# Fused pre-LN graph attention: head 2 of each group transposed by VectorE instead of TensorE, with a new slot schedule

## The edit

Head 2 joins heads 0 and 1 in the block transposes of VectorE for the first 28 slots; in the last four slots TensorE still transposes all heads. Each of the 16 moves per pair of slots then carries 96 KB instead of 64 KB. The room in SBUF comes from elsewhere: q and k keep two units instead of three, the transposed copy of TensorE's heads holds one head instead of two, and the attention output of a batch is written over the layer-normed rows of the same batch, which now have a place for each batch. The slots of the projections, of the layer norm of the second batch, of the output weights and of the attention's high and low parts are chosen anew, and the second adjacency matrix and Wo are loaded one slot earlier. Wv is staged where the moved blocks of odd pairs land.

```diff
 PARTS = 3
-QK_SLOTS = 3
-WORK_AT = {0: ("q", 1), 1: ("k", 1), 2: ("v", 2), 3: ("v", 3), 4: ("q", 2), 5: ("k", 2), 6: ("q", 3),
-           7: ("k", 3), 10: ("q", 4), 11: ("k", 4), 12: ("v", 4), 13: ("v", 5), 15: ("v", 6), 16: ("v", 7),
-           17: ("q", 5), 18: ("k", 5), 19: ("q", 6), 20: ("k", 6), 21: ("q", 7), 22: ("k", 7), 24: ("o", 0),
+QK_SLOTS = 2
+WORK_AT = {0: ("q", 1), 1: ("k", 1), 2: ("v", 2), 3: ("v", 3), 4: ("q", 2), 5: ("k", 2), 7: ("q", 3),
+           8: ("k", 3), 9: ("v", 4), 10: ("v", 5), 11: ("q", 4), 12: ("k", 4), 13: ("v", 6), 15: ("q", 5),
+           16: ("k", 5), 17: ("v", 7), 19: ("q", 6), 20: ("k", 6), 21: ("o", 0), 23: ("q", 7), 24: ("k", 7),
            25: ("o", 1), 27: ("o", 2), 28: ("o", 3), 29: ("p", 0), 30: ("p", 1), 31: ("p", 2)}
...
 BLOCK_SLOTS = SLOTS - 4
-BLOCK_HEADS = (0, 1)
-SIDE_AT = {2: [("v", 0)], 3: [("v", 1)], 8: [("h", 4), ("h", 5)], 9: [("h", 6), ("h", 7)]}
+BLOCK_HEADS = (0, 1, 2)
+SIDE_AT = {2: [("v", 0)], 3: [("v", 1)], 5: [("h", 4)], 6: [("h", 5)], 7: [("h", 6)], 8: [("h", 7)]}
+def act_copies(n):
+    return (3,) if n < BLOCK_SLOTS else (2, 3)
+def act_copied_by(n, j):
+    return sum(len(act_copies(m)) for m in range(n)) + act_copies(n).index(j) + 1
...
 def ring_order():
     order = []
     for n in range(SLOTS):
         if n > 0:
-            order += [("T", n - 1, j) for j in (2, 3)]
+            order += [("T", n - 1, j) for j in act_copies(n - 1)]
...
-ACT_COPIES = (2, 3)
 VECTOR_COPIES = (0, 1)
-OUTPUT_WEIGHTS_AT = {20: 0, 21: 1, 22: 2, 23: 3}
+OUTPUT_WEIGHTS_AT = {18: (0, 1), 19: (2,), 20: (3,)}
+ATTENTION_AT = {9: 0, 12: 1, 16: 2, 20: 3, 24: 4, 28: 5}
 RESIDUAL_AT = {9: 0, 10: 1, 12: 2, 13: 3}
 LAST_RESIDUAL_AT = {26: 0, 27: 1, 28: 2, 29: 3}
-STATS_AT = {4: (0, 1), 5: (2, 3)}
-APPLY_AT = {6: (0, 1), 7: (2, 3)}
+STATS_AT = {2: (0, 1), 3: (2, 3)}
+APPLY_AT = {4: (0, 1), 5: (2, 3)}
...
-        h_hi = sb("h_hi", [P, C, S], F32R)
-        h_lo = sb("h_lo", [P, C, S], F32R)
+        h_hi = [sb(f"h{b}_hi", [P, C, S], F32R) for b in range(B)]
+        h_lo = [sb(f"h{b}_lo", [P, C, S], F32R) for b in range(B)]
...
-        probs_t = sb("probs_t", [P, 2, 2, T, 2 * P], F32)
-        blocks_t = sb("blocks_t", [P, 2, T, 2, T, 2, DH], F32)
-        blocks = sb("blocks", [P, 2, T, 2, T, 2, DH], F32)
+        probs_t = sb("probs_t", [P, 2, T, 2 * P], F32)
+        blocks_t = sb("blocks_t", [P, 2, T, 2, T, len(BLOCK_HEADS), DH], F32)
+        blocks = sb("blocks", [P, 2, T, 2, T, len(BLOCK_HEADS), DH], F32)
-        attn_hi = sb("attn_hi", [P, G, S], F32R)
-        attn_lo = sb("attn_lo", [P, G, S], F32R)
...
         def attn_parts(b):
-            return (h_hi, h_lo) if b == B - 1 else (attn_hi, attn_lo)
+            return h_hi[b], h_lo[b]
...
             if name == "v":
-                return probs_t[:, 1, :, :, :].rearrange("p a t n -> p (a t n)").rearrange("p (c n) -> p c n", c=C)
+                return blocks_t[:, 1, :, :, :, :, :].rearrange("p a s y h i -> p (a s y h i)")[:, 0:C * D].rearrange(
+                    "p (c n) -> p c n", c=C)
...
             for n in range(BLOCK_SLOTS):
-                if n == 16:
+                if n == 9:
+                    sp.wait_ge(ring_full, ring_number(("h", 7)) + 1)
+                    load_adj(1)
+                if n == 15:
                     sp.wait_ge(mask_ready, 2 * T)
                     sp.dma_start(staged("o"), Wo.rearrange("(c p) n -> p c n", p=P)).then_inc(w_in["o"], DMA)
+                if n == 3:
+                    sp.wait_ge(w_split["v"], SPLITS["v"])
                 if n % 2 == 1:
                     pair = n // 2
                     sp.wait_ge(blocks_ready, len(BLOCK_HEADS) * (n + 1))
...
                     load_residual(0)
-                if n == 10:
-                    sp.wait_ge(ring_full, ring_number(("h", 7)) + 1)
-                    load_adj(1)
...
-            def attention_tail(u):
+            def attention_bias(u):
                 g = u % G
                 pool.wait_ge(attn_scaled, u + 1)
                 pool.tensor_scalar(attn[:, u % 2, :], attn[:, u % 2, :], bias["v"][:, g:g + 1], None,
                                    ALU.add).then_inc(attn_biased, 1)
+            def attention_lo(u):
+                g = u % G
                 pool.wait_ge(attn_hi_ready, u + 1)
                 hi, lo = attn_parts(u // G)
                 pool.tensor_tensor(lo[:, g, :], attn[:, u % 2, :], hi[:, g, :], ALU.subtract).then_inc(attn_ready, 1)
...
-                if n in OUTPUT_WEIGHTS_AT:
-                    c = OUTPUT_WEIGHTS_AT[n]
+                for c in OUTPUT_WEIGHTS_AT.get(n, ()):
                     pool.wait_ge(w_in["o"], DMA)
                     pool.wait_ge(work_full, WORK.index(("v", 7)) + 1)
                     pool.tensor_copy(w_hi["o"][:, c, :], staged("o")[:, c, :]).then_inc(output_hi_done, 1)
                     pool.wait_ge(output_hi_done, c + 1)
                     pool.tensor_tensor(w_lo["o"][:, c, :], staged("o")[:, c, :], w_hi["o"][:, c, :],
                                        ALU.subtract).then_inc(w_split["o"], 1)
+                if n in ATTENTION_AT:
+                    attention_lo(ATTENTION_AT[n])
...
                     copy_v(nth, ring_bank_of(item))
                 if kind == "h":
-                    act.wait_ge(work_full, WORK.index(("k", 3)) + 1)
                     rows_hi(nth, ring_bank_of(item))
...
             def attention_hi(u):
-                if u == G:
-                    act.wait_ge(work_full, WORK.index(("k", 7)) + 1)
+                if u % G == 0:
+                    act.wait_ge(work_full, WORK.index(("k", u + G - 1)) + 1)
                 act.wait_ge(attn_biased, u + 1)
                 act.copy(attn_parts(u // G)[0][:, u % G, :], attn[:, u % 2, :]).then_inc(attn_hi_ready, 1)
...
-                if n > 0:
+                if n > BLOCK_SLOTS:
                     copy_transposed(n - 1, 2)
                 exponential(n, 0)
...
-                if n >= 8 and n % 4 == 0:
-                    attention_hi((n - 8) // 4)
+                if n in ATTENTION_AT:
+                    attention_hi(ATTENTION_AT[n])
                 exponential(n, 3)
...
             for n in range(SLOTS):
                 maximum(n, 0)
                 maximum(n, 1)
+                maximum(n, 2)
+                maximum(n, 3)
                 for kind, nth in SIDE_AT.get(n, []):
                     if kind == "h":
                         rows_lo(nth, ring_bank_of((kind, nth)))
-                maximum(n, 2)
...
             for n in range(SLOTS):
                 scores(n)
+                if n > BLOCK_SLOTS:
+                    transpose_probs(n - 1, 2)
                 if n > 0:
-                    transpose_probs(n - 1, 2)
                     transpose_probs(n - 1, 3)
```

More of the change, by code:

```diff
@@ L186, in emptied @@
                 _, n, j = item
-                if j in ACT_COPIES:
-                    return act_copied, n * len(ACT_COPIES) + ACT_COPIES.index(j) + 1
+                if j in act_copies(n):
+                    return act_copied, act_copied_by(n, j)
                 return vector_copied, (n - BLOCK_SLOTS) * len(VECTOR_COPIES) + VECTOR_COPIES.index(j) + 1
@@ L224, in last_blocks_t @@
             return blocks_t[:, pair % 2, :, :, :, :, :].rearrange("p a s y h i -> p (a s y h i)").rearrange(
-                "p (j c n) -> p j c n", j=2, c=T)[:, j, :, :]
+                "p (j c n) -> p j c n", j=len(BLOCK_HEADS), c=T)[:, j, :, :]
         def staged(name):
@@ L373, in _ @@
                     work(WORK_AT[n - 1])
-                if n == 6:
+                if n == 4:
                     pool.wait_ge(ln_step, 2 * (2 * T + 1))
@@ L380, in _ @@
                 if n >= 7 and n % T == 3:
-                    attention_tail((n - 7) // T)
+                    attention_bias((n - 7) // T)
                 if n in RESIDUAL_AT:
                     residual_bias(0, RESIDUAL_AT[n], res_in, res_ready)
-                if n in OUTPUT_WEIGHTS_AT:
-                    c = OUTPUT_WEIGHTS_AT[n]
+                for c in OUTPUT_WEIGHTS_AT.get(n, ()):
                     pool.wait_ge(w_in["o"], DMA)
@@ L395, in _ @@
             work(WORK_AT[SLOTS - 1])
+            attention_lo(UNITS - 2)
         @block.scalar
@@ L412, in rows_hi @@
                 cols = slice((nth % T) * P, (nth % T + 1) * P)
-                act.activation(h_hi[:, :, cols], from_[:, :].rearrange("p (c n) -> p c n", c=C),
+                act.activation(h_hi[nth // T][:, :, cols], from_[:, :].rearrange("p (c n) -> p c n", c=C),
                                ACT.Relu).then_inc(h_hi_ready, 1)
@@ L461, in copy_transposed @@
                 item = ("T", n, j)
-                if n == 2 and j == ACT_COPIES[0]:
-                    act.wait_ge(w_split["v"], 2)
                 act.wait_ge(ring_full, ring_number(item) + 1)
                 wait(act, value_done, n // 2 - 1)
-                act.copy(probs_t[:, (n // 2) % 2, j - 2, :, (n % 2) * P:(n % 2 + 1) * P],
```

(29 more changed lines are left out.)

## The program it belongs to

```python
h = jnp.maximum(_layernorm(x, axis=-1), 0.0)
q, k, v = heads(h @ Wq + bq), heads(h @ Wk + bk), heads(h @ Wv + bv)
scores = jnp.einsum('bhqd,bhkd->bhqk', q, k) * scale
scores = jnp.where(adj[:, None] == 0, -jnp.inf, scores)
attn = jax.nn.softmax(scores, axis=-1)
out = jnp.einsum('bhqk,bhkd->bhqd', attn, v)
return x + (out.transpose(0, 2, 1, 3).reshape(b, s, 512) @ Wo + bo)
```

## Where the time went without the edit

| | before |
|---|---|
| median time of 3 runs | 242.09 us |
| profiled execution's own time | 242.86 us |
| span of the slowest core in it | 241.1 us |
| busy PE / DVE / ACT / POOL | 211.5 / 157.4 / 161.8 / 89.0 us |
| chain that ended last, share of PE | 64% |
| PE waits for the maxima (L786 <- L567) | 9.8 us, 6 times |
| PE waits for the low part of Wo (L699 <- L391) | 6.2 us, once |
| SyncE waits for block transposes (L280 <- L585) | 38.2 us, 8 times |
| moves of blocks, blocks_t<-blocks | 224 of 64.0 KB, 2.0 us each from issue to landing |

### Profiler output for the unedited kernel

How to read it: one execution, slowest core, us unless ns; L and a number is a source line. 1 busy time by engine, 2 the same in 40 slices (tenths; PEclk the granted TensorE clock), 3 DMA queues, 4 the chain that set the end, 5 groups by cost and what they waited for, 6 DMA issues and landing times.

```text
span 241.1 us, 5067 instructions; the slowest of 8 cores (236.9 to 241.1 us)
## 1 busy us (share of the span) xinstructions
PE 211.5 (88%) x1705; PEld 151.2 (63%) x1705; DVE 157.4 (65%) x391; ACT 161.8 (67%) x380; POOL 89.0 (37%) x88
## 2 busy tenths in 40 slices
PE   6779789899997749998899999999509999999994
PEld 6567457576765428675576777676306667676673
DVE  2794794627978866557987658584920679484624
ACT  2543877556888767593989787796840689596730
POOL 2353333004342270337203053399361142682240
PEclk9959999999999997999799999999756999999999
DMA  6999203342147513484243468443346034360004
GB/s 143 341 229 281 97 1 82 97 108 69 44 108 195 143 38 84 117 205 113 53 105 89 105 194 162 103 103 94 85 108 183 36 93 106 90 220 24 0 3 174
DMA packets 17682, 27.88 MB, mean 116 GB/s; under 512 B 4204, under 2 KB 4216, under 8 KB 17656
## 3 DMA queue, kind: packets, MB, share of 16 engines
q1 hardware_dynamic: 17656, 27.55, 43.4%
HBM read 10.75 MB, written 2.10 MB: 53 GB/s over the span
## 4 chain that ended last, share of the span: by engine, by line
PE 64%; ACT 9%; DVE 7%; issue 5%; POOL 2%; DVEq 0%; ACTq 0%; POOLq 0%
PE work L699 24%; PE ring L797 12%; PE value L826 11%; PE score L786 10%; ACT probs L457 5%; DVE probs L567 3%; PE ring L699 2%; ACT probs_t L467 2%; PE ring L759 2%; DVE blocks L585 1%; PE score L834 1%; PE score L837 1%; PE score L835 1%; POOL attn L334 1%; DVE h_lo L539 1%
## 5 line engine op out<-in xcount | busy, mean ns | idle before, releaser
L567 DVE CUSTOM_DVE_ANT_0 probs<-score,mask_q 128x512 f32<-128x512 f32 x128 | 80.7, 685 | 48.3 <-PE score L786 45.5
L457 ACT ACTIVATE probs<-probs,top 128x512 f32<-128x512 f32 x128 | 91.8, 722 | 9.0 <-DVE top L567 9.0
L467 ACT COPY probs_t<-ring 128x512 f32<-128x512 f32 x64 | 37.1, 581 | 32.2 <-PE ring L797 32.2
L797 PE MATMUL ring<-identf,probs 128*128 128x128 f32 x288 | 42.5, 290 | 1.0 <-ACT probs L457 0.6
L797 PEld LDWEIGHTS ring<-identf,probs 128*128 128x128 f32 x288 | 32.5, 146 | 15.8 <-ACT probs L457 8.1
L786 PE MATMUL score<-qk 32*128 32x512 f32 x384 | 31.8, 433 | 9.8 <-DVE top L567 9.8
L585 DVE STREAM_TRANSPOSE blocks<-probs 128x512 f32<-128x512 f32 x56 | 36.7, 689 | 0.6 <-ACT probs L457 0.5
L826 PE MATMUL value<-blocks_t,v_sb 128*32 128x256 f32 x256 | 31.5, 389 | 0.0
L826 PE MATMUL value<-probs_t,v_sb 128*32 128x256 f32 x256 | 31.4, 389 | 0.0
L786 PEld LDWEIGHTS score<-qk 32*128 32x128 f32 x384 | 16.1, 184 | 22.5 <-issue 11.3
L457 ACT ACTIVATION_READ_ACCUMULATOR probs<-probs,top 128x1 f32 x128 | 24.6, 192 | 0.0
(11 more groups left out here) (127 smaller groups left out, 352.7 us busy)
## 6 DMA issues: line engine op xcount, KB each, us to landing
blocks_t<-blocks SPq DMA_DIRECT2D x224, 64.0 KB, 2.0
x_sb<-in_x_dram SPq DMA_DIRECT2D x12, 256.0 KB, 4.7
probs<-in_L_gnn_Wq_dram SPq DMA_DIRECT2D x2, 512.0 KB, 7.2
probs<-in_L_gnn_Wk_dram SPq DMA_DIRECT2D x1, 1024.0 KB, 11.1
res<-in_adj_dram SPq DMA_DIRECT2D x4, 256.0 KB, 9.7
probs_t<-in_L_gnn_Wv_dram SPq DMA_DIRECT2D x1, 1024.0 KB, 14.7
res<-in_x_dram SPq DMA_DIRECT2D x4, 256.0 KB, 4.1
x_sb<-in_adj_dram SPq DMA_DIRECT2D x4, 256.0 KB, 3.7
```

The lines of the kernel that those rows point to most:

```text
L457: act.activation(probs[:, n % 2, j, :], probs[:, n % 2, j, :], ACT.Exp, bias=top[:, n, j:j + 1], scale=-1.0, accum_out=sums[:, n, j:j + 1] ...
L467: act.copy(probs_t[:, (n // 2) % 2, j - 2, :, (n % 2) * P:(n % 2 + 1) * P], ring_bank_of(item)[:, :].rearrange("p (c n) -> p c n", c=T)).t ...
L567: dve.tensor_tensor_reduce(probs[:, n % 2, j, :], score_bank[j][:, :], mask_q[:, n % T, :], -SCALE, POS_MAX, ALU.add, ALU.min, top[:, n, j ...
L797: mm = pe.transpose(to[:, c * P:(c + 1) * P], probs[:, n % 2, j, c * P:(c + 1) * P], identf[:, :])
```

## Expected

TensorE's chain of work was taken to set the pace, with SyncE's issue of moves as a new limit beside it. The sum was 242 - 10 (head 2) - 5 (schedule) + 2 (given back) = 229 us, range 220 to 240.

## Timing with the edit

The changed kernel takes 240.09 us against 241.38 us (medians of 20 runs each), 0.5% less. So the gain is 0.5 to 1.5%, where the forecast was about 5%. The profiled execution after took 237.65 us, its slowest core spans 235.9 us.

The account below looks back on a forecast made before the run.

Parts of the forecast that it names:

- TensorE loses half of its transposes: In 28 of 32 slots TensorE sheds head 2, half of 1.02 us: 1.02 us per pair, 14.3 us over 14 pairs.
- A move's issue is paid per move, not by its bytes: On SyncE, each move was assumed to stay at about 0.67 us to issue though its bytes grow by half.
- That floor lies beside TensorE's new pace, so I count 10 us of the 14.3: SyncE's 16 moves per pair take 10.6 us beside TensorE's shortened 10.65 us; 10 of 14.3 us saved were counted.
- Head 2's transposition, waiting for a third exponential: On VectorE, head 2's transposition waits for a third exponential; with two places for q and k, about 2 us lost.
- two places for q and k give back about 2 us: Fewer places for q and k, together with head 2's later transposition, cost about 2 us.
- VectorE's list: Eight maxima and six block transposes on VectorE make about 9.6 us per pair, just under the shortened 10.65 us.
- The earlier output weights and layer norm: Earlier output weights and second-batch layer norm shorten the 6.2 us weight-split wait and nearby slots by perhaps 5 us.
- The rival: SyncE's move cost grows by bytes: 1.0 us each, about 300 us; a quarter's increase, about 264 us; slower had chance 0.09.

## Afterwards

### Why the prediction was wrong

The forecast was 229 us (220 to 240). The kernel takes 240.1 us in the median of all 20 runs, and 237.7 us in the six fastest of them, with which the other kernels are compared here; before it took 241.4 us.

**Main cause.** VectorE's transposed blocks of a pair of slots reach their partitions by 16 moves that SyncE issues one after the other, 0.635 us each with the gap to the next and 10.0 to 12.1 us together, and TensorE's value products two slots later need the last of them. With head 2 off TensorE, the value products come too early for that where a slot holds no projection. In one such slot, number 18 of 32, the blocks were complete at 123.6 us in the profiled core and TensorE was ready for them at 135.2, but the moves began at 125.8, were issued until 137.9, and the last landed at 143.3: TensorE stood 8.2 us, and 13.5 us over the whole run, where before no wait for moves stood in its list. With 4 moves of the same bytes in place of 16, which leave the blocks in their partitions, the changed kernel takes 223.7 us instead of 237.7, and slot 18 takes 4.0 us instead of 12.0; the kernel before gains nothing from 4 moves (ratio 1.000, 0.997 to 1.003). The number of moves counts for more than the bytes: from slot 0 to slot 31 the changed kernel needs 190.3 us, with a third of each row left out and 16 moves kept 185.3, and with 4 moves 176.7, though the DMA engines are busy for 109 us in the second, about as little as the 100 us in the third.

**Point by point.**

- TensorE loses half of its transposes, 0.51 us a slot: right. The odd slots from 11 to 19 went from 4.7 to 4.2 us, and TensorE's busy time from 211.5 to 197.9 us.
- A move's issue is paid per move, not by its bytes: right. On the same core it took 591 ns for 64 KB and 592 ns for 96 KB. The Trainium skill's page Perfetto Trace Analysis, in its section What "DMA-bound" means, names a sequencer track that is solid with DMA slices as a limit of its own, and that window as the generation of descriptors, not the movement of data; SyncE's solid track from 90 to 137 us here agrees. But the kernel before had a nearly solid track too, from 120 to 152 us, and gained nothing from fewer moves: the track alone did not show the limit.
- "That floor lies beside TensorE's new pace, so I count 10 us of the 14.3": this step failed. I found 10.6 us of SyncE beside 10.65 us of TensorE and took them as two lists that run side by side, of which the longer is the time. But the moves stand in line: they begin when a pair's blocks are complete, and the value products begin when the last has landed. In slot 18 there were 11.6 us for that, and it took 19.7: 2.2 us until SyncE was free of earlier moves and the load of Wo, 12.1 us of issue, in which single moves took 1.3 and 1.75 us instead of 0.6, and the landing, late behind Wo. Nor was 10.65 us the pace everywhere: from slot 14 on, a pair in which one slot holds no projection takes 8.7 to 9.2 us with 4 moves. With head 2 on TensorE and all else as changed the kernel takes 230.95 us: moving head 2 did not bring 10 us, it cost 6.8 us.
- Head 2's transposition, waiting for a third exponential, and "two places for q and k give back about 2 us": far too small, apart from the moves. With 4 moves in both, head 2 on VectorE is worth 1.5 us instead of 14.3. Two slots show where the rest went. Slot 6 lasts 10.4 us with head 2 on VectorE and 6.6 without, and there the chain of the changed kernel runs through VectorE's layer norm of the second batch (1.91 us) and its maxima. Slot 21 lasts 7.9 us against 5.3, and there TensorE waits 2.0 us for GpSimd's low parts. Over the run with 4 moves, ScalarE waits 35.5 us for maxima with head 2 on VectorE and 3.2 without. VectorE's list, which I had at 9.6 us per pair, "just under" TensorE's 10.65, counted only maxima and transposes; the layer norm and the low parts come on top. This point is read from the traces; no run took VectorE's or GpSimd's work away.
- The earlier output weights and layer norm "should shorten the 6.2 us wait for the weight split and the slots around it by perhaps 5 us": right in kind, half the size. The schedule without head 2's move gains 10.4 us, and 9.2 us of that stand in the slot that waited for them, which went from 15.7 to 6.5 us. The wait was 6.2 us; after it the 12 matmuls of the projection took 5.3 us at a granted clock of 0.58, and 3.0 us at 1.00 in the next slot, so the wait cost more than its length. This schedule is where all of the measured gain comes from.
- The rival, a move's cost that grows with its bytes and a time near 264 us, did not come about, but a smaller part of it is there: where the 1 MB of Wo and the late moves meet, slot 18 took 12.0 us, and 8.3 with a third of the bytes left out, 8.5 with a quarter of Wo.

So 10.4 us gained by the schedule, 6.8 us lost by head 2's move through SyncE: 3.6 us are left.

### What to carry to other kernels

Work that is taken off the bounding engine and given to others is paid there. A queue of DMAs between a producer and a consumer is not a floor beside them: put the time from the complete data to the first use against the issue of all its DMAs plus the landing of the last, and do it at the place where the consumer comes earliest (here 11.6 us against 19.7 in the worst slot), not by the average length of a period. A cheap test of an issue limit is to keep the bytes and change the number of DMAs; and a change that bundles a new schedule with a new mechanism should be timed in both halves, as here the one hid that the other lost.

### What the runs showed of the hardware

One block move's issue takes 0.59 us of the 2.2 us from the start of its issue to its landing; 16 in a row are 10.0 to 12.1 us of one sequencer. The Trainium skill's page DMA: Bandwidth & Descriptors, in its section Issuing engines are not separate DMA queues, calls the time to initiate a DMA usually small relative to the DMA itself; for one move here it is about a quarter, and for a chain of 16 it made TensorE wait.

The same bytes in moves of 32 rows kept the DMA engines busy longer than in moves of 128 rows: 140 us against 100 us over the whole run, for 34.89 and 34.88 MB. The moves of 128 rows did not cross partitions, so which of the two, the rows or the crossing, makes it is open.

TensorE stood 8.2 us in slot 18 of the changed kernel, until 143.4 us. Its granted clock was 1.00 from 135 to 140 us, 0.52 from 140 to 145, about the lower of its two levels (1.2 of 2.4 GHz), and 0.79 in the next stretch. The value products after the wait took 3.6 us, and those of slot 20 1.9 us, so such a wait costs more than its own length. The windows from 135 to 150 us of the kernel after (busy us of PE, PEld, DVE, ACT, POOL; clock; DMA share; GB/s):

```profile
135.00:140.00 5.00, 0.23 (x3) 0.00 (x0) 1.72 (x6) 3.80 (x10) 3.69 (x4) 1.00 1.02 211
140.00:145.00 5.00, 1.59 (x16) 0.92 (x20) 1.49 (x3) 0.00 (x0) 0.00 (x0) 0.52 0.85 188
145.00:150.00 5.00, 5.00 (x43) 3.01 (x36) 2.27 (x8) 1.13 (x3) 0.00 (x0) 0.79 0.57 136
```
